# The last norm of an attention layer in an eight-core kernel: square root on ScalarE and reciprocal on VectorE in place of GpSimd's power

**Profiler page.** How to read it: one execution, slowest core, us unless ns; L and a number is a source line. 1 busy time by engine, 2 the same in 40 slices (tenths; PEclk the granted TensorE clock), 3 DMA queues, 4 the chain that set the end, 5 groups by cost and what they waited for, 6 DMA issues and landing times.

```text
span 798.4 us, 22924 instructions; the slowest of 8 cores (779.4 to 798.4 us)
## 1 busy us (share of the span) xinstructions
PE 631.8 (79%) x9432; PEld 459.4 (58%) x9432; DVE 543.4 (68%) x1610; ACT 249.7 (31%) x625; POOL 325.8 (41%) x482
## 2 busy tenths in 40 slices
PE   1648499989899866695999898975129999887997
PEld 1634265559788756544555697765102333577984
DVE  3579779966756979897999677798672333444550
ACT  0511202222446556220122235656302222411210
POOL 3508549962743465563699547445100000100000
PEclk9969789999958657797999999995558999989996
DMA  8266411112000000882111045300079996285001
GB/s 196 87 142 79 98 41 51 51 54 63 5 3 5 4 13 1 166 118 56 31 53 50 14 110 136 83 2 0 0 173 250 209 207 106 53 165 113 13 13 30
DMA packets 114170, 60.74 MB, mean 76 GB/s; under 512 B 61126, under 2 KB 104753, under 8 KB 113937
## 3 DMA queue, kind: packets, MB, share of 16 engines
q1 hardware_dynamic: 111762, 58.17, 35.4%
q10 hardware_dynamic: 2304, 1.10, 0.6%
HBM read 47.56 MB, written 8.72 MB: 70 GB/s over the span
## 4 chain that ended last, share of the span: by engine, by line
PE 55%; DVE 26%; POOL 5%; DMA 4%; ACT 3%; issue 3%; SPq 3%; ACTq 1%; DVEq 0%; POOLq 0%
PE bank L1279 6%; PE bank L1245 5%; PE bank L1499 4%; PE bank L1481 4%; DVE low_columns L513 3%; PE bank L1396 3%; PE bank L1223 3%; DVE low_columns L462 2%; PE bank L1258 2%; PE bank L1364 2%; DMA x_tiles<-scratch_x 2%; POOL low_columns L875 2%; PE bank L1308 2%; PE bank L1411 2%; PE bank L1416 2%
## 5 line engine op out<-in xcount | busy, mean ns | idle before, releaser
L863 POOL TENSOR_TENSOR columns<-columns 128x128 f32<-128x128 f32 (+1 forms) x264 | 119.1, 452 | 49.0 <-DVE columns L1640 47.3
L1640 DVE TENSOR_TENSOR columns<-bank,columns 128x384 f32<-128x384 f32 (+1 forms) x264 | 124.2, 542 | 8.1 <-PE bank L1245 7.7
L756 POOL TENSOR_TENSOR columns<-columns 128x132 f32<-128x132 f32 (+4 forms) x70 | 50.1, 716 | 119.4 <-DVE columns L1690 83.1
L875 POOL TENSOR_TENSOR low_columns<-low_columns 128x8 f32<-128x8 f32 (+1 forms) x32 | 64.8, 2028 | 14.2 <-DVE low_columns L399 12.4
L1245 PE MATMUL bank<-columns,low_columns 96*128 96x384 bf16 (+1 forms) x264 | 60.9, 332 | 4.8 <-DVE columns L1640 1.6
L1036 ACT ACTIVATE columns<-bank,low_columns 128x128 f32<-128x128 f32 x128 | 48.0, 455 | 36.1 <-PE bank L1364 22.8
L1279 PE MATMUL bank<-columns 128*32 128x128 f32 (+1 forms) x1584 | 56.9, 277 | 2.2 <-POOL columns L863 1.8
L913 POOL MEMSET columns<- 128x4160 f32 x1 | 3.6, 3567 | 124.5 <-DVE low_columns L1871 124.5
L363 PE MATMUL bank<-low_columns 128*128 128x8 f32 (+2 forms) x72 | 15.1, 330 | 44.8 <-DVE low_columns L513 29.3
L1588 DVE TENSOR_TENSOR columns<-columns,bank 128x1024 f32<-128x1024 f32 x42 | 48.0, 1212 | 2.6 <-PE bank L1204 2.5
L1279 PEld LDWEIGHTS bank<-columns 128*32 128x32 f32 x1584 | 40.0, 110 | 15.8 <-ACT columns L1001 10.8
(11 more groups left out here) (225 smaller groups left out, 1375.7 us busy)
## 6 DMA issues: line engine op xcount, KB each, us to landing
x_tiles<-scratch_x SPq DMA_DIRECT2D x28, 268.0 KB, 8.4
columns<-in_w3r SPq DMA_DIRECT2D x14, 520.0 KB, 5.5
columns<-in_w3i SPq DMA_DIRECT2D x14, 520.0 KB, 7.4
columns<-scratch_xb SPq DMA_DIRECT2D x32, 192.0 KB
scratch_xn<-columns SPq DMA_DIRECT2D x8, 512.0 KB, 6.0
columns<-scratch_xn SPq DMA_DIRECT2D x8, 512.0 KB, 10.6
x_tiles<-scratch_x SPq DMA_DIRECT2D x32, 67.0 KB, 5.7
low_columns<-in_x SPq DMA_DIRECT2D x4, 512.0 KB, 7.4
```

The source lines that it names most:

```text
L756: link(nc.gpsimd.tensor_tensor(o, a, b_, op), gp, "pool")
L863: nc.gpsimd.tensor_tensor(form(1), form(0), form(1), add).then_inc(S["comb_ready"], 1)
L875: nc.gpsimd.tensor_tensor(r, r, at(ROOT, [[0, n]]), ALU.pow).then_inc(S["rstd_ready"], 1)
L1640: v.tensor_tensor(sb[:, o:o + n], bank[(0, 1, 2, 7)[c % 4]][:, 0:n], sb[:, x:x + n], mult).then_inc(S["bx_ready"], 1)
```

**Timings so far.**

| what | value |
|---|---|
| median of 3 runs | 816.88 us |
| lowest and highest | 801.87 and 861.17 us |
| the profiled execution's own time | 800.23 us |
| its span (slowest core) | 798.4 us |
| spans of the cores | 779.4 to 798.4 us |
| TensorE, VectorE busy | 631.8 us (79%), 543.4 us (68%) |
| ScalarE, GpSimd busy | 249.7 us (31%), 325.8 us (41%) |
| line 875 (power), 32 instructions | 64.8 us busy, mean 2028 ns |

**Reference program.**

```python
def _inorm(x, w=None, b=None):
    mu = jnp.mean(x, axis=(-2, -1), keepdims=True)
    var = jnp.var(x, axis=(-2, -1), keepdims=True)
    y = (x - mu) * jax.lax.rsqrt(var + EPS)
    if w is not None:
        y = y * w[None, :, None, None] + b[None, :, None, None]
    return y
...
a = _inorm(p + xa, attn_w, attn_b)
an = _inorm(a, norm2_w, norm2_b)
m = _fno_layer(an, m0cw, m0sw, H, W, inner_norm=True, act=True)
m = _fno_layer(m, m1cw, m1sw, H, W, inner_norm=True, act=False)
out = _inorm(m, mon_w, mon_b) + a
```

**Modification.** The power of the last norm and the addition of epsilon before it are taken out. In their place ScalarE takes the square root of the variance plus epsilon from the bank, and VectorE takes the reciprocal of that. The roots of the first three rounds stand at the head of a step of ScalarE (steps 21, 23 and 25), ahead of its copies; that of the fourth stands behind the first four of the images that ScalarE scales in step 25. A one-element square root at the head of step 18, behind the last gelu, loads the table. The powers of the other norms stay on GpSimd.

```diff
--- before.py
+++ after.py
@@ -548,7 +548,7 @@
 
         def powers(i):
 
-            kinds = (("first", first_round(i - 1)), ("attention", attention_round(i - 1)), ("second", second_round(i - 1)), ("again", attention_round(i - 1)))
+            kinds = (("first", first_round(i - 1)), ("attention", attention_round(i - 1)), ("again", attention_round(i - 1)))
             return [(kind, k) for kind, k in kinds if k is not None]
 
         POWERS = [one for i in range(STEPS) for one in powers(i)]
@@ -564,7 +564,7 @@
                 return RS + 16 * k, 16
             if kind == "again":
                 return DV + 32 + 16 * k, 16
-            return (RS + 32 if kind == "first" else RS + 48) + 8 * (k % 2), 8
+            return RS + 32 + 8 * (k % 2), 8
 
         def y_tiles(g, t, block_=0, shift=0, lo=0, hi=128):
 
@@ -868,7 +868,7 @@
                         gp.wait_ge(S["power_in"], len(MADE) * L + MADE.index((kind, k)) + 1)
                     else:
 
-                        gp.wait_ge(S["std_ready"], (4 + NU // 2) * L + (3 if kind == "attention" else 5) + k)
+                        gp.wait_ge(S["std_ready"], (4 + NU // 2) * L + 3 + k)
                     r = sb[:, at_:at_ + n]
                     if kind == "again" or kind == "first" and k < NU // 2:
                         ts(r, r, EPS, None, add)
@@ -1002,7 +1002,17 @@
                                                     pat(3 + 3 * (kk % 2), 64 * cols * part, [[64, cols], [1, 64]]), ACT.Copy, scale=scale)
                     last.then_inc(S["acc_used"], 1)
                 rows_copy(KP_COUNT[L] - 1)
+                rounds["std"] += 2
+
+                def second_root(q):
+                    act_std(act, 8, 48 + 8 * (q % 2))
+
                 for i in range(STEPS):
+                    if i == AHEAD + 7 + NU:
+                        load_table(ACT.Sqrt)
+                    q = second_round(i - 1)
+                    if q is not None and q < NU // 2 - 1:
+                        second_root(q)
                     if 0 <= i - AHEAD - 3 < NM:
                         k = L * NM + i - AHEAD - 3
                         act.wait_ge(S["zc_psum"], k + 1)
@@ -1052,7 +1062,8 @@
                                 last = nc.scalar.activation(sb[:, o:o + 128], sb[:, o:o + 128], ACT.Identity,
                                                             bias=sb[:, C5 + f + n:C5 + f + n + 1], scale=sb[:, S5 + f + n:S5 + f + n + 1])
                             last.then_inc(S["out_ready"], 1)
-                rounds["std"] += 2 + NU // 2
+                            if k == 2 * (NU // 2 - 2):
+                                second_root(NU // 2 - 1)
 
 
             def copy_up(g):
@@ -1738,7 +1749,7 @@
 
                 def second_factors(q):
 
-                    dve.wait_ge(S["rstd_ready"], power_of(L, "second", q))
+                    dve_rstd(dve, 8, 48 + 8 * (q % 2))
                     s5, c5 = S5 + 8 * (q % 2), C5 + 8 * (q % 2)
                     if q >= 2:
 
@@ -1766,9 +1777,6 @@
                         dve.wait_ge(S["var_ready"], rounds["rstd"] + 1)
                         v.tensor_copy(col(AV + 16 * moved_hf, 16), bank[7][:, VAR + 16 * moved_hf:VAR + 16 * moved_hf + 16])
                         dve_var_out(dve, 16, 16 * moved_hf)
-                    if measured is not None:
-                        dve_var_out(dve, 8, 48 + 8 * (measured % 2))
-
                     n = i - AHEAD - 3
                     stats = 0 <= n < NM
                     if stats:
```

**Predicted.** The prediction took VectorE, waiting in order for the others' small results, to bound each attention layer's end; 1.9 us saved against 1.7 lost per layer, 0.4 us in all, gave 801.5 us, range 797 to 819.

**Effect.** Run time went up by 0.91%.

The changed kernel is slightly slower. Over 12 runs of each, its median is 808.27 us (802.49 to 861.81) against 801.62 us (796.2 to 861.17) for the kernel before; the ratio is 1.0091, with a 95% interval of 1.0057 to 1.0124, or about 7.3 us on 802. Some runs of either kernel fall into a slower state (up to 862 us), and the ratios in this document leave them out. The profiled execution took 802.49 us, with spans of 789.6 to 800.7 us; in the one profiled before they were 779.4 to 798.4 us.

A forecast was written before the change was run, and what follows sets the result against it.

The forecast's parts named there:

- The forecast of no change: Whole run: 1.9 us saved against 1.7 lost per attention layer, 0.4 us in all; within 2%, chance 0.92.
- The table load: ScalarE, ahead of the copies that VectorE's statistics follow: about 1.0 of its 1.28 us passed on, VectorE being nearly full.
- The first root: First round, ahead of the last copies on ScalarE: waits for TensorE's variance and delays VectorE's statistics, some 0.5 us lost.
- the reciprocals of the first two rounds: VectorE, where other work already covers the power: nothing saved, and the reciprocal costs some 0.15 us net.
- The savings: VectorE's waits for GpSimd's power before line 411: 0.5 us saved in the third round, 1.4 in the last.
- the table loads dropped at the next norm: Next group norm: loads that disappear were hidden behind VectorE's 6.3 us of statistics and give nothing.
- The counter-case: Load and first root delay the loop in full, ScalarE's scaling covers late savings: about 1.8 us lost per layer, some 804.

The follow-up runs named there:

- all three edits: The changed kernel with GpSimd's wait at the layer's end, no early table load and the first root behind its step's copies; ratio to the kernel before 0.9978 (0.9939 to 1.0016).

**Why the prediction was wrong.**

**The forecast of no change did not hold.** It said 801.5 us, and 0.2 us gained in each attention layer. The median of the changed kernel is 808.27 us and its ratio to the kernel before 1.0091, with an interval (1.0057 to 1.0124) that leaves 1 out: a loss of some 7.3 us. The change stayed within 2%, as was thought most likely. The stated range, 797 to 819 us, holds the median by luck: its upper part had been left for the scatter of the times, not for a loss.

**The main cause, missed altogether: GpSimd runs ahead into VectorE's way.** The step that failed is a term put at nothing: the prediction counted the waits for the power that VectorE is spared, but not what GpSimd does once the power no longer holds it. In the first attention layer that is the weight sums of the second, and GpSimd starts them at 285.89 us on core 4, some 14 us before the next group norm begins; in the kernel before it started them at 297.5 us, 4 us before it. Beside them three 128x512 additions of VectorE took 3.52 us where they take 1.92 us alone, and three 128x128 scalings 2.45 us where they take 0.86 us. The stretch that the change acts in, from the last skip term of the first transform layer (step 17) to the first statistics of the next group norm, grew from 45.88 to 50.61 us in the first attention layer and from 45.49 to 46.22 us in the second, which has no such sums behind it. With one wait that holds GpSimd back until VectorE is done, the first fell to 46.21 us. So 4.4 of the 5.5 us that the two stretches lost are this contention. Holding GpSimd back does not gain all of that, since the sums then run beside the group norm, which up to its first scaling took 13.66 us against 11.60 us in the changed kernel, 2.1 us more; in whole runs the ratio was 1.0059 (1.0014 to 1.0105), and that interval overlaps the one of the changed kernel.

The kernel before showed the effect at a smaller size, so it could have been seen ahead. The same instruction of the group norm, timeline of core 4: in the first row it stands beside GpSimd's 288-column sums, which run until 309.9 us; the second is the same instruction of the changed kernel, whose GpSimd is past them by then.

```profile
309.11 0.83 DVE L385 TENSOR_TENSOR low_columns<-low_columns 128x64 f32<-128x64 f32 x1
```

```profile
307.47 0.23 DVE L385 TENSOR_TENSOR low_columns<-low_columns 128x64 f32<-128x64 f32 x1
```

The Trainium skill, page "SBUF — State Buffer", section "SBUF: two separate sides", says that VectorE and GpSimd share one pair of ports as "an exclusive lock, not a bandwidth split", taken by a VectorE instruction with two SBUF inputs or in a two-port mode. By that rule the additions, and the scalings if they run in such a mode, wait for whole GpSimd sums, while a one-input statistic does not. The traces agree: in the changed kernel on core 4 the three scalings end at 294.67, 295.55 and 296.41 us, each 0.08 us behind the end of one GpSimd sum, and the 32 statistics of the group norm took 6.30 us in both layers of the kernel before, though GpSimd's 288-column sums ran beside them in the first layer only. That it is the port, and not something else that the two engines share, was not tried.

**The table load: right in kind, too small.** The prediction let 1.0 of its 1.28 us through. The statistics behind it came 1.31 us later, and without the early load and the one-element root that makes it the stretches were 1.42 and 1.51 us shorter. VectorE has no slack there, so the whole load is passed on. The Trainium skill, page "ScalarE: Activation LUTs", section "What ACT_TABLE_LOAD costs", gives about 1283 ns for the load, which the 1.28 us of every load here confirm, and a drain of about 1380 ns with it; in these traces the load began 0.02 us after the gelu, and the next instruction 0.02 us after the load, so no such drain shows.

**The first root: right in kind, too small.** It was put at 0.5 us for holding up the copies behind it. On core 4, second attention layer, VectorE ran 1.31 us behind the kernel before ahead of the root, and 2.22 us behind after its wait for the copies: 0.91 us lost. With the reciprocals of the first two rounds, some 0.24 us each and not the 0.15 in all that was counted, it was 2.70 us behind where the second round's scale is made (line 411). With the root moved behind the copies the stretches were about 0.95 us shorter.

**The savings: right.** The third round was put at 0.5 us and the last at 1.4 us. In the second attention layer of core 4, where nothing else disturbs them, VectorE came from 2.70 us behind at line 411 of the second round to 2.15 us in the third and 0.72 us in the last: 0.55 and 1.43 us. With GpSimd held back, no early load and the root behind the copies the stretches are 2.05 and 1.66 us shorter than before. That the table loads dropped at the next norm were hidden, as the prediction said, also holds: in the kernel before, the load for the group norm behind the first attention layer ended at 308.95 us, ahead of the variance that the root behind it needs, which came out of instructions that began at 309.98 us.

**The counter-case.** The prediction's strongest way to a loss was that the load and the first root hold up the loop in full while ScalarE's scaling covers the savings, 1.8 us a layer. The first half came true, the second did not: the savings were there, and with GpSimd held back the stretches were 0.33 and 0.80 us longer than before, not 1.8.

**What stays open.** The two stretches and the one behind them account for 4.9 us (4.7 and 0.7 lost, 0.5 back), of some 7.3. The rest is not explained: in the parts where nothing was changed the two profiled executions differ as much either way, the mean core of the changed kernel being 3.7 us shorter up to the first layer's last skip term and 2.4 us longer in the third layer. The granted TensorE clock differs between cores there. From the first products of the second layer to its last skip term the cores of every kernel fall on a few levels. Windows of 10 us at the same place in two cores of the kernel before, core 4 and then core 3; the seventh figure is the granted clock:

```profile
484.20:494.20 10.00, 8.10 (x170) 7.00 (x158) 5.21 (x28) 6.27 (x15) 6.61 (x8) 1.00 0.62 142
```

```profile
485.90:495.90 10.00, 8.09 (x136) 6.95 (x136) 6.58 (x35) 6.91 (x16) 8.16 (x9) 0.78 0.46 108
```

Core 4 keeps the full clock there and takes 138.2 us for the part; core 3 is granted 0.78 of it in this window and 0.71 in the next, and 0.83 and 0.66 in two earlier ones, so part of each at 1.2 in place of 2.4 GHz, and takes 144.9 us. The mean of the eight cores is 141.0 us before, 142.4 us with the change, 144.9 us with GpSimd held back and 144.1 us with all three edits. Each is one execution, so whether a kernel's timing picks the level or chance does was not settled; with the 2.1 us lost again in the norm it could account for the held-back kernel's gaining less in whole runs than in its stretch, which is not shown.

**What to carry to other kernels.**

When work is taken off an engine, look at what that engine does next in its program, and at who runs beside it then: the wait that disappears may have kept two engines apart. Here GpSimd's freed time cost VectorE, on the path, 4.4 us. One wait gave them back at that place, and 2.1 us went again where the sums ran instead, so look also at what the moved work then runs beside. A table load ahead of a copy costs its full length where the engine that waits for the copy has no slack, and a root there costs also its wait for the variance (0.9 us for an instruction of 0.27 us). Behind the copy, or in idle time that the profile shows, they cost nothing here.

**What the runs showed of the hardware.**

VectorE's additions of two SBUF tensors and its scalings stretch beside GpSimd's 288-column sums: 128x128 scalings took 0.82 us each instead of 0.29, 128x512 additions 1.17 instead of 0.64, an 8-column scaling 0.65 instead of 0.23. GpSimd lost much less, its six sums going from 5.22 us, beside the group norm in the kernel before, to 5.52 us. The statistics instruction did not stretch at all: 32 of them took 6.30 us with and without the sums beside them.

In one execution of the kernel before, the part from the second layer's first products to its last skip term took 138.2, 142.7 or 144.9 us on different cores; the granted TensorE clock was 1.00 throughout on a core of the first kind and fell to 0.83, 0.66, 0.78 and 0.71 in four windows of 10 us on one of the last.
